# A gated graph layer with row normalization: one sigmoid per step, and normalized rows placed between the links of the scale chain

### What does this kernel compute?

```
h    = relu(concat(x[src], x[dst], edge_attr) @ W1 + b1)     # 25000 x 384 -> 128
msg  = h @ W2 + b2                                           # 128 -> 128
gate = sigmoid(concat(msg, edge_weight) @ Wa + ba)           # 129 -> 1
out  = segment_sum(msg * gate, dst, 100000)
y    = x + out
y    = (y - mean(y)) / sqrt(var(y) + 1e-5)                   # per row of 128
```

### Which lines change?

The gate's logits get an instruction of their own on VectorE: the 129th column of the four tiles plus `lin` goes to `logit` (128x4), ahead of the bias addition, which now covers 128 columns instead of 129. ScalarE makes one sigmoid over `logit` instead of four with a bias each, and it waits for `logit` alone before that and for `raw` after it. The VectorE rows of a batch's third chunk, and VectorE's share of the rows of `near`, move from the odd step to the even step after it, where they are placed one by one between the dependent instructions of the next batch's `scales`. Several semaphore waits on ScalarE, TensorE and VectorE that others imply are dropped.

```diff
--- before.py
+++ after.py
@@ -224,7 +224,8 @@
         turned = sb("turned", [P, 2, 3, G * P])
         hid = sb("hid", [P, 2, G * P])
         weight = sb("weight", [P, 2, G])
-        raw = sb("raw", [P, 2, G, F + 1])
+        raw = sb("raw", [P, 2, G, F])
+        logit = sb("logit", [P, 2, G])
         gated = sb("gated", [P, 2, G, F])
         acc = sb("acc", [P, 2, G, F])
         head = sb("head", [P, 2, F])
@@ -309,7 +310,7 @@
         def msg(j):
             return msg_ps[:, j // 2, (j % 2) * 256:(j % 2) * 256 + F + 1]
 
-        msgs = msg_ps[:].rearrange("p a (b c) -> p a b c", b=2)[:, :, :, 0:F + 1]
+        msgs = msg_ps[:].rearrange("p a (b c) -> p a b c", b=2)
 
         src_in = sem("src_in")
         line_in = sem("line_in")
@@ -351,6 +352,7 @@
         hid_ps_ready = sem("hid_ps_ready")
         hid_ready = sem("hid_ready")
         msg_ready = sem("msg_ready")
+        logit_ready = sem("logit_ready")
         raw_ready = sem("raw_ready")
         weight_ready = sem("weight_ready")
         gated_ready = sem("gated_ready")
@@ -705,34 +707,24 @@
         def _(act):
             def turn(k):
                 for c in range(3):
+
                     act.wait_ge(turned_ps_ready, 3 * k + c + 1)
-                    if c == 0:
-                        wait(act, hid_ps_ready, k - 1)
                     act.activation(turned[:, k % 2, c], turn_ps[:, c], ACT.Copy).then_inc(turned_ready, 1)
 
             def relu(k):
+
                 act.wait_ge(hid_ps_ready, k + 1)
-                wait(act, msg_ready, k - 1)
                 act.activation(hid[:, k % 2], hid_ps[:], ACT.Relu, bias=b1_col[:, 0:1]).then_inc(hid_ready, 1)
 
             def gates(k):
-                kind, i = STEPS[k]
-                first = (LISTS * LT if kind == D_ else 0) + i * G
+                act.wait_ge(logit_ready, k + 1)
+                act.activation(weight[:, k % 2], logit[:, k % 2], ACT.Sigmoid).then_inc(weight_ready, 1)
                 act.wait_ge(raw_ready, k + 1)
-                if k == 0:
-                    act.wait_ge(lin_ready, 2)
+
+
+                act.wait_ge(weight_ready, k + 1)
                 for j in range(G):
-                    last = act.activation(weight[:, k % 2, j:j + 1], raw[:, k % 2, j, F:F + 1], ACT.Sigmoid,
-                                          bias=lin[:, first + j:first + j + 1])
-                last.then_inc(weight_ready, 1)
-                act.wait_ge(weight_ready, k + 1)
-
-                if is_list(k - 2):
-                    act.wait_ge(stashed, STEPS[k - 2][1] + 1)
-                elif is_near(k - 2):
-                    act.wait_ge(sum_ready, USE[(D_, near_number(STEPS[k - 2][1]), G - 1)] + 1)
-                for j in range(G):
-                    act.activation(gated[:, k % 2, j, :], raw[:, k % 2, j, 0:F], ACT.Copy,
+                    act.activation(gated[:, k % 2, j, :], raw[:, k % 2, j, :], ACT.Copy,
                                    scale=weight[:, k % 2, j:j + 1]).then_inc(gated_ready, 1)
 
             def norm(row, b, col, parts=P):
@@ -835,7 +827,7 @@
                 kind, i = STEPS[k]
                 s = k % RING
                 pe.wait_ge(src_got[s], 16 * G * (k // RING + 1))
-                wait(pe, turned_ready, 3 * k)
+
                 for j in range(G):
                     last = pe.transpose(turn_ps[:, 0, j * P:(j + 1) * P], rows_src[:, s, j, :], ident[:])
                 last.then_inc(turned_ps_ready, 1)
@@ -860,15 +852,15 @@
                 last.then_inc(turned_ps_ready, 1)
 
             def hidden(k):
+
                 pe.wait_ge(turned_ready, 3 * k + 3)
-                wait(pe, hid_ready, k)
                 for c in range(3):
                     last = pe.matmul(hid_ps[:], w1[:, c, :], turned[:, k % 2, c, :], start=(c == 0), stop=(c == 2))
                 last.then_inc(hid_ps_ready, 1)
 
             def messages(k):
+
                 pe.wait_ge(hid_ready, k + 1)
-                wait(pe, raw_ready, k)
                 if k == 0:
 
                     pe.wait_ge(lin_ready, 2)
@@ -1113,15 +1105,18 @@
             settle()
             dve.tensor_tensor(over[0:1, :], over[0:1, :], flags[0:1, 5:6], ALU.add).then_inc(fall_ready, 1)
 
-            def scales(st, calc_, to, sem_, base, final):
+            def scales(st, calc_, to, sem_, base, final, beside=()):
                 mean_e, m2_e, mean_o, m2_o = (st[:, :, i] for i in (1, 2, 4, 5))
                 mean2, apart, v, y, a = (calc_[:, i] for i in range(5))
                 n = [0]
+
+                others = iter(beside)
 
                 def then(ins, wait_=True):
                     n[0] += 1
                     ins.then_inc(sem_, 1)
                     if wait_:
+                        do([row for row in [next(others, None)] if row])
                         dve.wait_ge(sem_, base + n[0])
 
                 then(dve.tensor_tensor(mean2, mean_e, mean_o, ALU.add), False)
@@ -1141,12 +1136,13 @@
                 dve.tensor_scalar(to[:, 0], y, unit, None, ALU.mult).then_inc(final, 1)
                 dve.scalar_tensor_tensor(to[:, 1], mean2, -0.5 * unit, y, ALU.mult, ALU.mult).then_inc(final, 1)
                 assert n[0] == SSTEPS
+                do(others)
 
             def stat_rows(b, some):
                 return [(stat_row, b, i, r) for i in some if chunk_of_batch(b, i) is not None for r in range(ROWS)]
 
-            def norm_rows(b):
-                return [(norm_row, b, i, r) for i in range(TRIO) if chunk_of_batch(b, i) is not None
+            def norm_rows(b, some):
+                return [(norm_row, b, i, r) for i in some if chunk_of_batch(b, i) is not None
                         for r in range(ACT_ROWS[i], ROWS)]
 
             def do(some):
@@ -1187,28 +1183,39 @@
                     last = dve.bn_stats(stats[:, b % 2, COLS[b]["near"] + r, :], near[:, low_ + r, :])
                 last.then_inc(stat_ready, 1)
 
+            def near_norm_rows(b):
+                if b not in NEAR_OUT:
+                    return []
+                low_, high_ = NEAR_OUT[b]
+                return [(near_norm_row, b, high_, r) for r in range(low_ + NEAR_ACT, high_)]
+
+            def near_norm_row(b, high_, r):
+                low_ = NEAR_OUT[b][0]
+                if r == low_ + NEAR_ACT:
+                    dve.wait_ge(scale_ready, 2 * (b + 1))
+                col = COLS[b]["near"] + r - low_
+                ins = dve.tensor_scalar(near[:, r, :], near[:, r, :], sc[:, b % 2, 0, col:col + 1],
+                                        sc[:, b % 2, 1, col:col + 1], ALU.mult, ALU.add)
+                if r == high_ - 1:
+                    ins.then_inc(near_dve_normed, 1)
+
             def near_norms(b):
-                low_, high_ = NEAR_OUT[b]
+
+                assert not near_norm_rows(b)
                 dve.wait_ge(scale_ready, 2 * (b + 1))
-                rows_ = range(NEAR_ACT, high_ - low_)
-                if not rows_:
-                    dve.sem_inc(near_dve_normed, 1)
-                for r in rows_:
-                    col = COLS[b]["near"] + r
-                    ins = dve.tensor_scalar(near[:, low_ + r, :], near[:, low_ + r, :], sc[:, b % 2, 0, col:col + 1],
-                                            sc[:, b % 2, 1, col:col + 1], ALU.mult, ALU.add)
-                    if r == rows_[-1]:
-                        ins.then_inc(near_dve_normed, 1)
-
-            def batch_scales(b):
+                dve.sem_inc(near_dve_normed, 1)
+
+            def batch_scales(b, beside):
                 n = STATS_BEFORE[b + 1]
                 dve.wait_ge(stat_ready, n)
                 wait(dve, scale_free, b - 1)
                 if not WIDTH[b]:
+                    do(beside)
                     dve.sem_inc(scale_step, SSTEPS)
                     dve.sem_inc(scale_ready, 2)
                     return
-                scales(stats[:, b % 2, 0:WIDTH[b], :], sc_calc[:, :, 0:WIDTH[b]], sc[:, b % 2, :, 0:WIDTH[b]], scale_step, SSTEPS * b, scale_ready)
+                scales(stats[:, b % 2, 0:WIDTH[b], :], sc_calc[:, :, 0:WIDTH[b]], sc[:, b % 2, :, 0:WIDTH[b]], scale_step, SSTEPS * b,
+                       scale_ready, beside)
 
             def sum_list(k, beside):
                 i = STEPS[k][1]
@@ -1304,10 +1311,17 @@
                 last.then_inc(place_ready, 1)
 
             def add_bias(k):
+                kind, i = STEPS[k]
+                first = (LISTS * LT if kind == D_ else 0) + i * G
+
                 dve.wait_ge(msg_ready, k + 1)
-                wait(dve, gated_ready, G * (k - 1))
-                dve.tensor_tensor(raw[:, k % 2].rearrange("p (a b) f -> p a b f", a=2), msgs,
-                                  b2_all[:].unsqueeze(1).unsqueeze(1).to_broadcast([P, 2, 2, F + 1]), ALU.add).then_inc(raw_ready, 1)
+                if k == 0:
+                    dve.wait_ge(lin_ready, 2)
+                dve.tensor_tensor(logit[:, k % 2].rearrange("p (a b f) -> p a b f", a=2, b=2), msgs[:, :, :, F:F + 1],
```

(13 more changed lines are left out.)

### What did one profiled run look like?

The page is one execution under the profiler, slowest core; times in us unless marked ns, Lnnn a source line. Parts: engine busy times, 40 slices in busy tenths (PEclk is TensorE's granted clock), DMA queues, the critical chain, the costliest instruction groups (busy, mean ns, idle before and its releaser), DMA issues. The chain is left out here.

```text
span 653.7 us, 9367 instructions
## 1 busy us (share of the span) xinstructions
PE 394.2 (60%) x1902; PEld 283.0 (43%) x1902; DVE 505.7 (77%) x2097; ACT 456.3 (70%) x1236; POOL 461.9 (71%) x473
## 2 busy tenths in 40 slices
PE   1773867263575784749567676657665756797400
PEld 0451736142344562626445455435454444475300
DVE  4869997599987888897699998996969986647400
ACT  0356799388997787679659797696978599764410
POOL 7777772267617777777777777777777777777772
PEclk9996889776878786979878796958888978888655
DMA  6996698986899499786896888978987867831320
GB/s 158 337 343 231 238 313 250 307 307 231 286 290 342 151 298 291 261 279 230 273 324 214 316 273 264 329 245 265 318 276 251 287 198 239 219 105 48 90 62 19
DMA packets 75693, 159.40 MB, mean 244 GB/s; under 512 B 13906, under 2 KB 42518, under 8 KB 75634
## 3 DMA queue, kind: packets, MB, share of 16 engines
q1 hardware_dynamic: 60914, 129.47, 58.9%
q0 software_dynamic: 14720, 29.32, 15.6%
HBM read 99.75 MB, written 59.95 MB: 244 GB/s over the span
## 5 line engine op out<-in xcount | busy, mean ns | idle before, releaser
L739 ACT ACTIVATE nodes<-nodes,sc 128x128 f32<-128x128 f32 (+1 forms) x462 | 184.0, 486 | 0.0
L1161 DVE BATCH_NORM_STATS2 stats<-nodes 128x6 f32<-128x128 f32 (+1 forms) x693 | 152.8, 277 | 29.8 <-DMA nodes<-x 29.7
L623 POOL DMA_INDIRECT rows_dst<-x,dst_list x132 | 129.1, 978 | 65.9 <-issue 38.4
L631 POOL DMA_INDIRECT out<-stash,row_idx x132 | 134.5, 1019 | 53.7 <-issue 39.6
L866 PE MATMUL hid_ps<-turned,w 128*128 128x512 f32 x294 | 159.8, 686 | 4.6 <-ACT turned L711 4.4
L614 POOL DMA_INDIRECT rows_src<-x,src_list x132 | 130.9, 992 | 40.2 <-issue 38.7
L876 PE MATMUL msg_ps<-w2x,hid 128*128 128x129 f32 x392 | 68.6, 330 | 94.4 <-ACT hid L716 94.3
L711 ACT ACTIVATE turned<-turn_ps 128x512 f32<-128x512 f32 x147 | 78.7, 588 | 61.7 <-PE turn_ps L840 35.9
L876 PEld LDWEIGHTS msg_ps<-w2x,hid 128*128 128x128 f32 x392 | 61.2, 238 | 100.1 <-ACT hid L716 100.0
L866 PEld LDWEIGHTS hid_ps<-turned,w 128*128 128x128 f32 x294 | 61.5, 224 | 69.4 <-issue 60.2
L725 ACT ACTIVATE weight<-raw,lin 128x1 f32<-128x1 f32 x196 | 41.6, 285 | 69.3 <-DVE raw L1309 69.1
(11 more groups left out here) (145 smaller groups left out, 471.6 us busy)
## 6 DMA issues: line engine op xcount, KB each, us to landing
nodes<-x SPq DMA_DIRECT2D x62, 704.0 KB, 6.6
out<-nodes SPq DMA_DIRECT2D x62, 704.0 KB, 4.7
attr_in<-edge_attr SPq DMA_DIRECT2D x49, 256.0 KB, 7.8
near_dst<-line SPq DMA_DIRECT2D x16, 256.0 KB
near_x<-x SPq DMA_DIRECT2D x20, 192.0 KB
out<-near SPq DMA_DIRECT2D x5, 704.0 KB, 7.4
near_x<-x SPq DMA_DIRECT2D x24, 128.0 KB
rows_src<-x,src_list POOLq DMA_INDIRECT x132
```

The lines of the kernel that those rows point to most:

```text
L623: pool.indirect_dma_start(out=rows_dst[:, i % RING, j, :], out_offset=None, in_=x[:, :], in_offset=bass.IndirectOffsetOnAxis(ap=column(dst ...
L631: pool.indirect_dma_start(out=out[:, :], out_offset=bass.IndirectOffsetOnAxis(ap=column(row_idx, i, j), axis=0), in_=stash[:, list_slot(i) ...
L739: return act.activation(row, row, ACT.Identity, scale=sc[0:parts, b % 2, 0, col:col + 1], bias=sc[0:parts, b % 2, 1, col:col + 1])
L1161: ins = dve.bn_stats(stats[0:n, b % 2, COLS[b]["nodes"] + i * ROWS + r, :], nodes[0:n, u, r, :])
```

### How long did it take before?

| | before |
|---|---|
| median of three runs | 654.74 us (653.74 to 655.9) |
| the profiled execution: time, span | 655.46 us, 653.7 us |
| TensorE, busy | 394.2 us (60%) |
| VectorE, busy | 505.7 us (77%) |
| ScalarE, busy | 456.3 us (70%) |
| GpSimd, busy | 461.9 us (71%) |
| mean granted TensorE clock | 0.828 |
| moved by DMA | 159.40 MB, mean 244 GB/s |

### What was expected?

The prediction took GpSimd to set the end, with 460.2 us fixed behind its first scatter at 193.50 us; 13 x 0.6 = 7.8 us at most, less 1.5, gave about 6.3 us gain, hence 648.5 us, range 641 to 654.5.

### Did it help?

The edit saved 0.5% of the run time.

The changed kernel took 651.93 us (median of 7 runs, 650.54 to 652.85) beside 655.88 us of the kernel before (7 runs): a ratio of 0.995, 95% interval 0.9929 to 0.9971. By the ratio that is about 3.3 us less (the medians differ by 3.95), a gain that is clear of the noise and half of the forecast one. The two profiled executions differ by 2.6 us in span (653.7 and 651.1 us).

What follows compares the result with a forecast made beforehand.

Steps and rivals of the forecast that it cites:

- GpSimd sets the end: From GpSimd's first scatter at 193.50 us, 460.2 us follow whatever other engines do; a gain must come from reaching it earlier.
- The price of the gate: On ScalarE, four sigmoids take 0.85 us, one 128x4 about a quarter to a third: about 0.6 us saved a step.
- The step that failed: ScalarE's saving counts in the 13 steps ahead of the first scatter: 7.8 us at most, less 1.5, about 6.3 us.
- The moved rows and the dropped waits: VectorE rows between scale links fill gaps of hundredths of a microsecond; dropped waits were already met; nothing counted for both.
- The way to the other side: Late third-chunk rows delay stores, reloads and stashes; GpSimd gets some 9 us of new waits, about 657 us; slower: chance 0.10.

### Why the prediction had the direction and half of the size

**What was right.** GpSimd sets the end from its first scatter on, and a large gain must come from an earlier first scatter. With the 3.1 MB load of `near` (the first 48 blocks) issued later and in quarters instead of whole, the first scatter came 9.1 us earlier and the profiled span was 10.0 us shorter. In ten traces the time behind the first scatter, less what GpSimd's instructions took beyond their usual length, was 443.9 to 444.1 us.

**The price of the gate was right.** Where ScalarE goes from work to work, sigmoid and first scaled copy were 0.89 us apart before (171.83 and 172.72) and 0.30 us after (171.93 and 172.23), so 0.6 us a step were saved, as forecast. All 49 steps together freed 31 us of ScalarE.

**The step that failed: that this saving counts in all but a few of the 13 steps ahead of the first scatter (7.8 us, less 1.5, so 6.3).** It was taken from a stretch around 182 to 187 us where ScalarE works without pause, and carried over to every step. The first scatter moved by 0.77 us, and by 1.6 us with the single sigmoid alone; positions in single traces vary by about 1 us. The main cause of the small gain is that ScalarE alone doesn't pace these steps, so that its saved time becomes waiting: from 40 to 193.5 us it was busy 7.1 us less after the change (121.0 to 113.9) and waited 7.1 us more (32.1 to 39.2), mostly for VectorE's additions and TensorE. With three times the sigmoid's saving, 18 us of ScalarE's row work left out, the first scatter came only 1.85 us earlier. From the issue of the load of `near` (103 us) to the first scatter pass about 90 us whose sum hardly depends on ScalarE or VectorE: 90.30 before, 89.90 after the change, 88.84 with 18 us of ScalarE's work left out, 91.63 with 18 us of VectorE's left out, 89.64 with both left out. About half of that work lies behind the issue of the load. With ScalarE's work alone gone it waited 24.2 us for VectorE between 100 and 193 us (15.3 before); with VectorE's alone gone VectorE waited 16.7 us for loads of chunks (9.5 before).

What sets the pace in the engine's place is shown in part. The long load of `near` in front of the loads of chunks accounts for up to 9 us: with the load put later and split, steps 7 to 11 ran 9.0 us ahead. It also takes leads back: with work left out on both engines the lead of 4.2 us at its issue had shrunk to 0.9 us at step 8 and was 4.9 us again at the first scatter, so by this trace the engines do count behind step 8 when both are lighter. In the whole 90 us SyncE's waits for ScalarE's rows shrank from 37.4 to 24.2 us and its waits for stores of chunks to land grew from 17.6 to 26.0. A store of `near` issued 3.7 us earlier needed 10.8 us instead of 6.5 to land. Whether the amount of bytes (DMA busy 0.88 of this stretch) or the round of store and reload of the six chunk buffers holds the rest is not separated, and no run tried TensorE (busy 51 of the 90 us) or its order of work.

**Where the gain did arise.** Ahead of the load of `near` lighter engines do help: with 8 us less of VectorE's and 6 us less of ScalarE's work there, that load was issued 4.2 us earlier. With the single sigmoid alone it was 1.2 us earlier and in the changed kernel 0.4 us, no more than single traces vary. With the single sigmoid alone the kernel took 0.9974 (0.9955 to 0.9994) of the time before, with the whole change 0.995; the parts are too small against the noise to say which of them made up the rest.

**A term that the sum did not have.** 1.8 of the 2.6 us in the profiled pair lie behind the first scatter, where I had taken 460.2 us as fixed. GpSimd's indirect DMAs take longer when VectorE runs certain instructions beside them: 16.1 us in all before, 14.3 after. It was 13.9 to 16.5 us over ten traces of ten kernels. The kernel with the moved rows alone had 14.1 us, in an execution of 652.25 us beside its median of 655.06, and showed no gain in its time (0.9994, 0.9974 to 1.0014). No kernel was traced twice, so it is open how much of the 1.8 us belongs to the change and how much to the execution. Nothing in the forecast's mechanism leads to it, so as far as it adds to the gain in the forecast's direction, that is luck.

**The moved rows and the dropped waits.** The forecast counted nothing for both, as between the links of the scale chain there are gaps of hundredths of a microsecond only. By the trace the rows gain more than such gaps: in step 10 the chain took 3.28 us before (158.57 to 161.85) and 4.36 us (159.37 to 163.73) with eight rows in it, 0.13 us a row, where rows one after another start 0.26 us apart. VectorE was busy 496.1 us with the moved rows alone, and 505.7 before. At the end nothing of it showed: the rows alone took 0.9994 of the time before, and the change without them 0.9987 (0.9968 to 1.0006), no effect that these runs can measure, in either direction. I had suspected that rows placed ahead of an even step's logits take the gain back, since the logits of step 10 came 1.9 us later than the bias addition before (163.73 for 161.85); the runs do not bear it out. The dropped waits were not tried by themselves. The way to the other side, late reloads that give GpSimd new waits behind its first scatter, did not occur: the profile after shows no such wait.

### What carries over to other kernels?

When one event starts a stretch of fixed length, look for what paces the way to that event, stretch by stretch, and don't carry a busy stretch over to its neighbours. Leaving work out on each suspected engine, alone and then together, tells whether an engine sets the pace, if the lead is read step by step and not only at the end; here about 9 us less on VectorE and 11 on ScalarE gave 0.7 us net behind the long load, and moving that load gave 9 us. In this kernel a load that is read ten steps later should not have been issued whole in front of loads that are read in the next step. Positions read from one trace each need a difference well above their own scatter, here about 1 us.

### What did the runs show of the hardware?

Here a GpSimd indirect DMA of 128 rows is usually busy for 0.94 us (gather) or 0.97 us (scatter) and is followed by 0.30 us of issue; beside some VectorE instructions it takes longer. The timeline of the kernel before shows one of the longest:

```profile
193.07 1.75 DVE L1291 TENSOR_TENSOR pick<-near_dst,node_of 128x1536 f32<-128x1536 int32 x1
193.50 2.20 POOL L631 DMA_INDIRECT out<-stash,row_idx  x1 [13.74 <-DMA out<-near]
```

The scatter started 0.43 us into VectorE's comparison and took 2.20 us for 0.97; it ended 0.88 us behind the comparison's end. The additions into `stash` (two inputs from SBUF, 0.67 us) lengthened it by up to 0.6 us, and the instructions that make `place` (one input) by 0.3 us. That fits a scatter that did next to nothing until the comparison had ended, and then took nearly its usual time.

The Trainium skill, in "GPSIMD Engine Reference", section Specifications, lists GpSimd's SBUF interfaces as shared with VectorE, with contention for VectorE instructions that have two SBUF inputs or run in a 2-port perf mode. By that the trace agrees for comparison and addition, which have two SBUF inputs, with 1.2 and up to 0.6 us more; which mode the `place` instructions ran in is shown by no run here. The Trainium skill, in "SBUF — State Buffer", section "A bandwidth-pool intuition that's wrong", describes such a clash as a block until VectorE's instruction ends plus some 115 ns, and not as a slowdown in proportion; the trace fits a block, but GpSimd's instruction ended 0.88 us behind VectorE's.

The chain of the scales waits between its links by semaphore, and yet its links start only 0.24 us apart at 0.21 us each (step 10 before). With a row between them they start 0.38 us apart, though the row alone is listed with 0.34 us:

```profile
160.11 0.20 DVE L1125 SCALAR_TENSOR_TENSOR sc_calc<-sc_calc 128x51 f32<-128x51 f32 x1
160.23 0.34 DVE L1167 TENSOR_SCALAR nodes<-nodes,sc 128x128 f32<-128x128 f32 x1
160.49 0.20 DVE L1126 SCALAR_TENSOR_TENSOR sc_calc<-sc_calc 128x51 f32<-128x51 f32 x1
```

Each of these starts 0.12 or 0.26 us behind the one before, while that one still runs. So the little idle time between the links, 0.04 us, understates what other work fits between them.
